# A macaron block with routed experts on eight cores: the second pass's bf16 weight loads move from SyncE's queue to ScalarE's

## The chip, the cores and the metric

The kernel runs on all 8 cores of one Trainium2 chip; each core takes 2048 of the 16384 rows, with a halo of 32 rows on either side for the attention. The metric is the device time of the slowest core in microseconds (us).

## The reference

Three residual layers over `x` of 16384 x 1024, float32: a mixture of experts, a banded attention, and the same mixture again.

```python
def ffn(x, ...):                       # D = H = 1024, E = 15, K = 3
    shared = relu(xt @ sW1 + sb1) @ sW2 + sb2
    probs = softmax(xt @ router_W + router_b)
    top_p, top_i = top_k(probs, K)
    cw = zeros((n, E)).at[arange(n)[:, None], top_i].set(top_p)
    h = relu(einsum('nd,edh->neh', xt, eW1) + eb1)
    ye = einsum('neh,ehd->ned', h, eW2) + eb2
    return shared + einsum('ned,ne->nd', ye, cw)

x = x + 0.5 * ffn(layernorm(x), ...)
x = x + attn(layernorm(x), ...)        # window of 32 rows to either side, 16 heads
x = x + 0.5 * ffn(layernorm(x), ...)
```

## The kernel before

`ffn` (called twice, `ps` = "p1" and "p3") normalizes the core's rows, writes them in bf16 to DRAM (`zd`), routes them, and then works expert by expert: the rows of an expert are gathered from `zd` by index, transposed by TensorE, multiplied with the expert's two 1024 x 1024 matrices and stored as float32 rows in `Yd`. `attention` and `tail` gather those rows again, weight and add them. This change concerns the second pass, "p3", and the first matrices of `tail`.

**Rows of an expert.** In "p3" an expert has room for 640 rows: a main part of 4 blocks of 128 rows and a rest part of one block (`subs3`). TensorE runs `mm1` (L521; its matmuls are L533) on the main part, then `mm2` (L538; L550) block by block, two halves of 512 columns each. By the number of rows that the routing gave, it skips block 3 and the rest part (`skipped`, L509) or computes them; if it skips, it still raises the semaphores that others wait for. Between these steps it transposes the next expert's gathered rows (L659).

**Weights.** The ring has four slots of 2 MB; each matrix is a unit, and unit u goes to slot u mod 4. Experts 4, 8, 11 and 14 (`DIRECT`) are loaded as float32 and cast to bf16 by GpSimd's queue (`issue_w`, L323). All others, and the shared pair of `tail`, have been copied in bf16 to `wb` earlier and are loaded from there by `load_wb` (L302; the DMA is L313), which waits for the copy, then for the last reader of the slot's former unit (`last_user`), and issues one 2 MB DMA.

**SyncE** (`sp_prog`, L1007) does two things in the expert loop of "p3", in one order written by hand: it stores each finished block to `Yd` (L1043, 0.5 MB, after `yev`, which VectorE raises), and at the rest part of expert r it loads expert r + 2's first matrix ahead of the rest part's store (L1038) and its second matrix behind it (L1045). Expert 0's and expert 1's matrices are loaded before the loop.

**VectorE** copies each half of a block's result out of PSUM (L995) into one of two buffers `Ys`; before the first half it waits until the store that last read this buffer, that of two blocks before, has landed. TensorE has three PSUM banks for these halves, so it can be at most three halves ahead of VectorE.

**ScalarE** (`act_prog`, L689) applies the relu to the eight groups of `mm1` (`relu1`, L679; L685): two PSUM banks alternate, so the relu of one group has to be done before TensorE begins the group after the next. It also copies the transposed rows to SBUF (L754). At the rest part it branches: it computes the relus or only raises their semaphores, and then copies one element (L746).

**GpSimd** (`pool_prog`, L1050) asks for the gathers of the expert after the next, and for the float32 matrices of the `DIRECT` experts: the second one at the start of the expert before, the first one at the end of the expert two before.

Of the kernel before, what the change touches and what calls it, by code (L numbers as in the profile page):

```python
# [93 lines left out]
def emit(nc, book):  # L94
# [29 lines left out]
    with es:  # L124
# [99 lines left out]
        xs = [sig(f"x_loaded{i}") for i in range(5)]  # L224
        wl = [sig(f"w_loaded{i}") for i in range(4)]
        wh = [sig(f"wb_loaded{i}") for i in range(4)]
        cvt = [sig(f"wb_written{e}") for e in range(NE)]
        swst = [sig(f"shared_w_written{m}") for m in range(2)]
        mvr = sig("ln_var_ready")
# [55 lines left out]
        def from_wb(tag):  # L285
            return tag[1] in MID.values() or (tag[0] in ("p3", "t") and tag[1] not in DIRECT)

        def pe_need_w(pe, tag):
            u = units[tag]
            if from_wb(tag):  # L290
                pe.wait_ge(*wh[u % 4].at(u))
            else:
                pe.wait_ge(*wl[u % 4].at(u))
# [8 lines left out]
        def load_wb(sy, tag):  # L302
            u = units[tag]
            _, e, m = tag
            if e == "s" or e in MID.values():
                sy.wait_ge(*swst[m - 1].at("end"))
                e = NE
            else:
                sy.wait_ge(*cvt[e].at("end"))
            if u - 4 in last_user:  # L310
                s, key = last_user[u - 4]
                sy.wait_ge(*s.at(key))
            sy.dma_start(ring[:, u % 4].rearrange("p c n -> p (c n)"), wb[e, m - 1]  # L313
                         ).then_inc(*wh[u % 4].up(u, 16))

        def keep_shared(sy, m):

# [15 lines left out]
        def ffn(ps, nch, early, cap, zd, Yd, nblk, subs, load_x, first_w, converted, next_w, split):  # L333
# [345 lines left out]
            def relu1(s, i, again=False):  # L679

                w = P * subs[i][2]
                for dh in range(8):
                    n = hseq[("m1", i, dh)]
                    s.wait_ge(*m1d.at((ps, i, dh)))
                    s.activation(H[:, dh, 0:w], bank[2 + n % 2][:, 0:w], AF.Relu,  # L685
                                 bias=eb1c[:, dh, subs[i][0]:subs[i][0] + 1]
                                 ).then_inc(*(hr.again() if again else hr.up((ps, n))))

            def act_prog(s):  # L689
                cnt = s.alloc_register(f"rows_of_expert_act_{ps}")  # L690
# [6 lines left out]
                for it in seq:  # L697
# [36 lines left out]
                    elif k == "m1":  # L734
                        i = it[1]
                        if split and subs[i][2] == 4:
                            s.reg_load(cnt, nint[0:1, subs[i][0]:subs[i][0] + 1])
                        if subs[i][2] == 4:
                            relu1(s, i)
                        else:  # L740
                            with s.If_lt(cnt, 4 * P + 1):
                                s.wait_ge(*m1d.at((ps, i, 7)))
                                s.nop().then_inc(*hr.up_all([(ps, hseq[("m1", i, dh)]) for dh in range(8)]))
                            with s.Else():
                                relu1(s, i, True)
                            s.copy(cwT[0:1, 2, 0:1], cwb[0:1, 0, 0:1])  # L746
                    elif k == "gt":
                        _, i, b = it
                        n = tseq[it]
                        s.wait_ge(*tdn.at((ps, n)))  # L750
                        if i == 0:
                            s.wait_ge(*idr.at(ps))
                        pt = bankh[n % 2].rearrange("p (c t) -> p c t", t=P)
                        s.copy(xt(i, b), pt).then_inc(*tev.up((ps, n)))  # L754
                    elif k == "bt":
                        j = it[1]
                        n = tseq[("bi", j)]
                        s.wait_ge(*tdn.at((ps, n)))
                        if j >= 2:
                            s.wait_ge(*m2d.at((ps, "bi", j - 2, 1)))  # L760
                        s.copy(cwT[:, j % 2, :], bankh[n % 2][0:16, 0:P]).then_inc(*tev.up((ps, n)))
# [245 lines left out]
            def sp_prog(sy):  # L1007
# [25 lines left out]
                for i in range(nsub):  # L1033
                    r, b0 = subs[i][0:2]
                    if r in mid:
                        load_wb(sy, (ps, mid[r], 1))
                        load_wb(sy, (ps, mid[r], 2))
                    if not load_x and lastsub[r] == i and r + 2 <= NE and r + 2 not in DIRECT:  # L1038
                        load_wb(sy, (ps, r + 2, 1) if r + 2 < NE else ("t", "s", 1))
                    for b in range(subs[i][2]):  # L1040
                        yb = ybn[(i, b)]
                        sy.wait_ge(*yev.at((ps, yseq[("m2", i, b, 1)])))
                        sy.dma_start(Yd[P * (b0 + b):P * (b0 + b + 1), :],  # L1043
                                     Ys[yb % 2]).then_inc(*yst[yb % 2].up((ps, yb), 16))
                    if not load_x and lastsub[r] == i and r + 2 <= NE and r + 2 not in DIRECT:  # L1045
                        load_wb(sy, (ps, r + 2, 2) if r + 2 < NE else ("t", "s", 2))
                for yb in (len(ybn) - 2, len(ybn) - 1):
                    sy.wait_ge(*yst[yb % 2].at((ps, yb)))

# [884 lines left out]
```

## Time and profile before

| what | us |
|---|---|
| three runs | 2015.12, 2036.81 (median), 2086.08 |
| profiled execution | 2011.3 |
| its span (slowest core, core 1) | 2009.8 |
| spans of the eight cores | 1980.3 to 2009.8 |
| TensorE busy in that span | 1654.6 (82%) |

The profile describes one execution. Its page and the answers of its trace are for core 1 unless another core is named. An idle time is put down to what released the engine; "issue" means that the trace shows no releaser. The profiled execution's own time is 1.5 us longer than its span.

### The profile page before, as it was taken

Reading aid. Unit: us, or ns where it says so; the run is one execution under the profiler, and the core shown is the slowest. Engines: PE = TensorE matmul, PEld = TensorE weight load, DVE = VectorE, ACT = ScalarE, POOL = GpSimd, SP = SyncE. Lnnn points to the kernel's source line nnn. Section 1 sums busy time; section 2 is a strip of 40 time slices with the busy share of each in tenths; the row PEclk is TensorE's granted clock in tenths of the full one; section 3 lists DMA queues with packets and bytes.
Section 4 is the critical chain, followed back from the end, with each engine's and each line's share of the span. In section 5 each row is a group of like instructions: output and inputs, shape, how many; then the busy total and the mean of one; then the engine's idle time right before and its main releaser. Section 6 shows DMA issues by size and latency. Waiting matters only on the chain. (4 is left out here: it accounts for less than half of the span.)

```text
span 2009.8 us, 30132 instructions; the slowest of 8 cores (1980.3 to 2009.8 us)
## 1 busy us (share of the span) xinstructions
PE 1654.6 (82%) x10294; PEld 828.5 (41%) x10294; DVE 702.1 (35%) x1323; ACT 748.5 (37%) x1506; POOL 443.7 (22%) x427
## 2 busy tenths in 40 slices
PE   1777989998999771688989998589999988988790
PEld 0434434443444330454455554334444444444340
DVE  4283112111211125345655334373222322221267
ACT  2512222232223211256677677413333433423210
POOL 1002111111111104245453335002120211110253
PEclk9997989999999895798999998699999999999895
DMA  9997999999999989469997789984789796977698
GB/s 248 221 130 135 206 197 234 183 209 197 246 181 209 189 188 212 127 117 147 146 150 118 98 104 192 161 130 136 239 214 303 242 228 217 237 245 165 197 325 285
DMA packets 129121, 387.19 MB, mean 193 GB/s; under 512 B 11093, under 2 KB 11349, under 8 KB 124856
## 3 DMA queue, kind: packets, MB, share of 16 engines
q0 software_dynamic: 94944, 221.39, 64.7%
q1 hardware_dynamic: 31816, 154.94, 22.0%
q10 hardware_dynamic: 2192, 8.65, 1.4%
q8 instruction: 101, 1.65, 0.3%
q14 instruction: 68, 0.56, 0.1%
HBM read 431.80 MB, written 138.02 MB: 284 GB/s over the span
## 5 line engine op out<-in xcount | busy, mean ns | idle before, releaser
L550 PE MATMUL bk<-m,m 128*128 128x512 bf16 x1888 | 439.6, 387 | 24.9 <-DVE m L995 21.4
L533 PE MATMUL bk<-m,m 128*128 128x512 bf16 (+1 forms) x2112 | 439.9, 369 | 15.4 <-issue 9.1
L995 DVE COPY m<-bk 128x512 f32<-128x512 f32 x270 | 181.0, 689 | 452.9 <-PE bk L550 259.1
L533 PEld LDWEIGHTS bk<-m,m 128*128 128x128 bf16 x2112 | 198.3, 99 | 245.4 <-issue 27.9
L550 PEld LDWEIGHTS bk<-m,m 128*128 128x128 bf16 x1888 | 181.6, 99 | 238.8 <-issue 50.0
L685 ACT ACTIVATE m<-bk,m 128x512 bf16<-128x512 f32 (+1 forms) x264 | 173.4, 658 | 275.7 <-PE bk L533 275.0
L754 ACT COPY m<-bk 128x1024 bf16<-128x1024 bf16 x135 | 133.8, 1014 | 270.6 <-PE bk L659 267.8
L1075 POOL DMA_INDIRECT m<-zd,m x105 | 101.6, 967 | 381.9 <-issue 192.7
L1004 DVE TENSOR_TENSOR m<-bk,m 128x512 f32<-128x512 f32 (+1 forms) x66 | 42.2, 685 | 361.2 <-PE bk L675 361.2
L1399 PE MATMUL bk<-m,m 128*128 128x256 bf16 (+1 forms) x1088 | 135.5, 281 | 31.8 <-ACT m L1535 16.1
L1671 POOL TENSOR_TENSOR m<-m,m 128x768 bf16<-128x768 bf16 x64 | 103.4, 1615 | 189.7 <-DVE m L1648 189.7
L1552 ACT ACTIVATE m<-bk,m 128x192 bf16<-128x192 f32 x256 | 104.1, 420 | 76.5 <-DVE m L1641 76.3
L1399 PEld LDWEIGHTS bk<-m,m 128*128 128x128 bf16 x1088 | 101.9, 102 | 55.7 <-issue 35.2
L659 PE MATMUL bk<-m,m 128*128 128x128 bf16 x1080 | 80.4, 223 | 34.2 <-DMA m<-zd,m 30.6
L606 PE MATMUL bk<-m,m 128*128 128x512 bf16 (+1 forms) x448 | 96.1, 370 | 11.3 <-DMA m<-sW 10.4
L330 POOL DMA_DIRECT2D m<-eW x38 | 35.2, 926 | 300.0 <-PE bk L533 163.7
L630 PE MATMUL bk<-m,m 128*128 128x512 bf16 (+1 forms) x400 | 93.0, 386 | 7.1 <-ACT m L732 6.8
L659 PEld LDWEIGHTS bk<-m,m 128*128 128x128 bf16 x1080 | 68.2, 99 | 64.7 <-issue 48.0
L1641 DVE TENSOR_REDUCE m<-bk 128x2 f32<-128x384 f32 x128 | 65.4, 552 | 77.8 <-PE bk L1448 73.0
L1666 POOL DMA_INDIRECT m<-Yd,m x51 | 55.3, 1084 | 137.8 <-DVEq L1585 94.8
L732 ACT ACTIVATE m<-bk,m 128x512 bf16<-128x512 f32 (+1 forms) x56 | 35.6, 639 | 125.6 <-PE bk L606 124.4
L569 PE MATMUL bk<-m,m 128*128 128x128 bf16 (+1 forms) x264 | 26.9, 264 | 66.6 <-ACT m L715 64.8
(170 smaller groups left out, 1677.7 us busy)
## 6 DMA issues: line engine op xcount, KB each, us to landing
m<-eW POOLq DMA_DIRECT2D x38, 2048.0 KB, 29.5
Yd<-m SPq DMA_DIRECT2D x135, 512.0 KB
m<-wb SPq DMA_DIRECT2D x30, 2048.0 KB
wb<-eW POOLq DMA_DIRECT2D x72, 512.0 KB, 10.7
m<-x ACTq DMA_DIRECT2D x4, 2048.0 KB, 23.5
zd<-m SPq DMA_DIRECT2D x32, 256.0 KB, 9.5
wb<-eW POOLq DMA_DIRECT2D x4, 2048.0 KB, 68.5
out<-m SPq DMA_DIRECT2D x16, 512.0 KB
```

What stands on the lines that cost most here:

```text
L533: mm = pe.matmul(bank[2 + n % 2][:, 0:w], wt[:, c, dh * P:(dh + 1) * P], XT[:, c, 0:w] if subs[i][2] == 4 else XT5[:, c, :], start=(c == 0 ...
L550: mm = pe.matmul(ybank[q % 3], H[:, c, b * P:b * P + P], wt[:, c, 512 * n:512 * n + 512], start=(c == 0), stop=(c == DC - 1))
L606: mm = pe.matmul(bank[2 + n % 2][:, 0:w], wt[:, c, dh * P:(dh + 1) * P], zT[:, c, c0:c0 + w], start=(c == 0), stop=(c == DC - 1))
L630: mm = pe.matmul(ybank[q % 3][0:w, :], H[:, c, b * P:b * P + w], wt[:, c, 512 * n:512 * n + 512], start=(c == 0), stop=(c == DC - 1))
L659: mm = pe.transpose(pt[:, c, :], xg[h][:, c * P:(c + 1) * P], ident)
L685: s.activation(H[:, dh, 0:w], bank[2 + n % 2][:, 0:w], AF.Relu, bias=eb1c[:, dh, subs[i][0]:subs[i][0] + 1]).then_inc(*(hr.again() if agai ...
L754: s.copy(xt(i, b), pt).then_inc(*tev.up((ps, n)))
L995: v.tensor_copy(Ys[yb % 2][:, 512 * n:512 * n + 512], ybank[q % 3]).then_inc(*yev.up((ps, q)))
L1075: g.indirect_dma_start(xg[h], None, zd, bass.IndirectOffsetOnAxis(ap=idx[:, b0 + b:b0 + b + 1], axis=0)).then_inc(*gx[h].up((ps, i), 16))
L1399: mm = pe.matmul(bk[:, 0:w], wt[:, c, do * P:(do + 1) * P], zTg[g % 2][:, c, c0:c0 + w], start=(c == 0), stop=(c == DC - 1))
L1552: ins = s.activation(esc[u % 2][:, e, :], sbk(u)[e // 2][:, 192 * (e % 2):192 * (e % 2) + 192], AF.Exp, bias=nmx[u % 2][:, e:e + 1], accum ...
L1671: g.tensor_tensor(out=esc[u % 2], in0=esc[u % 2], in1=ssm[u % 2].unsqueeze(2).broadcast_to((P, 4, 192)), op=ALU.mult).then_inc(*nrm.up(u))
```

## The change

ScalarE issues the 20 bf16 loads of experts 2, 3, 5, 6, 7, 9, 10, 12 and 13 and of `tail`'s shared pair. The first matrix of expert e + 2 is asked for after the rest part's branch and one-element copy of expert e; the second matrix of expert e + 1 after the second relu of expert e. These loads raise semaphores of their own (`wa`), for which TensorE waits. The loads ahead of the loop stay with SyncE, and GpSimd's program is as it was.

```diff
@@ -224,6 +224,7 @@
+        wa = [sig(f"wb_loaded_act{i}") for i in range(4)]
@@ -285,9 +286,14 @@
+        def by_act(tag):
+            return from_wb(tag) and (tag[0] == "t" or tag[0] == "p3" and tag[1] not in ("s", 0, 1))
+
         def pe_need_w(pe, tag):
             u = units[tag]
-            if from_wb(tag):
+            if by_act(tag):
+                pe.wait_ge(*wa[u % 4].at(u))
+            elif from_wb(tag):
                 pe.wait_ge(*wh[u % 4].at(u))
@@ -311,7 +317,7 @@
             sy.dma_start(ring[:, u % 4].rearrange("p c n -> p (c n)"), wb[e, m - 1]
-                         ).then_inc(*wh[u % 4].up(u, 16))
+                         ).then_inc(*(wa if by_act(tag) else wh)[u % 4].up(u, 16))
@@ -685,6 +691,9 @@
                                  ).then_inc(*(hr.again() if again else hr.up((ps, n))))
+                    e = subs[i][0]
+                    if split and subs[i][2] == 4 and dh == 1 and e >= 1 and e + 1 not in DIRECT:
+                        load_wb(s, (ps, e + 1, 2) if e + 1 < NE else ("t", "s", 2))
@@ -744,6 +753,9 @@
                             s.copy(cwT[0:1, 2, 0:1], cwb[0:1, 0, 0:1])
+                            e = subs[i][0]
+                            if e + 2 <= NE and e + 2 not in DIRECT:
+                                load_wb(s, (ps, e + 2, 1) if e + 2 < NE else ("t", "s", 1))
@@ -1035,15 +1047,11 @@
-                    if not load_x and lastsub[r] == i and r + 2 <= NE and r + 2 not in DIRECT:
-                        load_wb(sy, (ps, r + 2, 1) if r + 2 < NE else ("t", "s", 1))
                     for b in range(subs[i][2]):
                         yb = ybn[(i, b)]
                         sy.wait_ge(*yev.at((ps, yseq[("m2", i, b, 1)])))
                         sy.dma_start(Yd[P * (b0 + b):P * (b0 + b + 1), :],
                                      Ys[yb % 2]).then_inc(*yst[yb % 2].up((ps, yb), 16))
-                    if not load_x and lastsub[r] == i and r + 2 <= NE and r + 2 not in DIRECT:
-                        load_wb(sy, (ps, r + 2, 2) if r + 2 < NE else ("t", "s", 2))
```

On SyncE, at the start of the loop (`m2_44` is the ring; `Yd3<-m10_52` and `Yd3<-m11_53` are stores of the two `Ys` buffers; in brackets the semaphores that a DMA waits for). Before:

```order
L313 DMA m2_44<-wb 128x8192 [waits wb_written1,mm2_done]
L1043 DMA Yd3<-m10_52 128x1024 [waits mm2_out]
L1043 DMA Yd3<-m11_53 128x1024 [waits mm2_out]
L1043 DMA Yd3<-m10_52 128x1024 [waits mm2_out]
L1043 DMA Yd3<-m11_53 128x1024 [waits mm2_out]
L313 DMA m2_44<-wb 128x8192 [waits wb_written2,mm1_done]
L1043 DMA Yd3<-m10_52 128x1024 [waits mm2_out]
L313 DMA m2_44<-wb 128x8192 [waits wb_written2,mm2_done]
L1043 DMA Yd3<-m11_53 128x1024 [waits mm2_out]
```

With the change, from the same row on:

```order
L319 DMA m2_44<-wb 128x8192 [waits wb_written1,mm2_done]
L1053 DMA Yd3<-m10_52 128x1024 [waits mm2_out]
L1053 DMA Yd3<-m11_53 128x1024 [waits mm2_out]
L1053 DMA Yd3<-m10_52 128x1024 [waits mm2_out]
L1053 DMA Yd3<-m11_53 128x1024 [waits mm2_out]
L1053 DMA Yd3<-m10_52 128x1024 [waits mm2_out]
L1053 DMA Yd3<-m11_53 128x1024 [waits mm2_out]
```

The loads that wait for expert 2's bf16 copy (`wb_written2`) are gone from between the stores, and so are those of the later experts, `wb_written9` for one, which stood in the same way around expert 7's rest store.

On ScalarE, from expert 7's rest part to expert 8's relus (`m_44` is the ring, `m_51` the relu's output `H`). Before:

```order
L743 NO_OP [waits mm1_done]
L741 UNCONDITIONAL_BRANCH
L685 ACTIVATE m_51<-bk,m_61 128x128 [waits mm1_done] x8
L744 UNCONDITIONAL_BRANCH
L746 COPY m_66<-m_65 1x1
L737 TENSOR_LOAD m_69
L685 ACTIVATE m_51<-bk,m_61 128x512 [waits mm1_done] x8
```

With the change:

```order
L752 NO_OP [waits mm1_done]
L750 UNCONDITIONAL_BRANCH
L691 ACTIVATE m_51<-bk,m_61 128x128 [waits mm1_done] x8
L753 UNCONDITIONAL_BRANCH
L755 COPY m_66<-m_65 1x1
L319 DMA m_44<-wb 128x8192 [waits wb_written9,mm1_done]
L746 TENSOR_LOAD m_69
L691 ACTIVATE m_51<-bk,m_61 128x512 [waits mm1_done] x2
L319 DMA m_44<-wb 128x8192 [waits wb_written9,mm2_done]
L691 ACTIVATE m_51<-bk,m_61 128x512 [waits mm1_done] x6
```

Expert 9's first load now follows the one-element copy, and its second load splits expert 8's eight relus into two and six.

## Rows read from the trace of the kernel before

**Rows 1.** Spans and mean granted clock of the cores

```profile
core 1: 2009.8 us, clock 0.929
core 2: 2006.5 us, clock 0.926
```

**Rows 2.** TensorE's waits, core 1, 1380 to 1905 us: total us, times, longest

```profile
PE bk L550 <- DVE m L995: 10.1, 3, 6.5
PE bk L533 <- issue: 9.1, 3, 3.8
PE bk L659 <- DMA m<-zd,m: 2.1, 3, 1.4
```

**Rows 3.** Timeline of TensorE, core 1: start, us, line [idle before <-releaser]

```profile
1668.02 1.89 PE L550 MATMUL bk<-m,m 128*128 128x512 bf16 x8 [3.12 <-DVE m L995]
...
1775.07 3.57 PE L550 MATMUL bk<-m,m 128*128 128x512 bf16 x8 [6.49 <-DVE m L995]
```

**Rows 4.** Timeline of VectorE, core 1

```profile
1631.85 1.29 DVE L995 COPY m<-bk 128x512 f32<-128x512 f32 x2 [6.96 <-DMA Yd<-m]
...
1667.18 1.29 DVE L995 COPY m<-bk 128x512 f32<-128x512 f32 x2 [7.37 <-DMA Yd<-m]
...
1774.23 1.89 DVE L995 COPY m<-bk 128x512 f32<-128x512 f32 x3 [10.75 <-DMA Yd<-m]
```

**Rows 5.** Timeline of SyncE, core 1: its DMA issues

```profile
1405.68 12.27 SPq L1043 DMA_DIRECT2D Yd<-m  x4
...
1620.61 16.26 SPq L1043 DMA_DIRECT2D Yd<-m  x4
1637.03 0.53 SPq L313 DMA_DIRECT2D m<-wb  x1
...
1644.89 0.37 SPq L313 DMA_DIRECT2D m<-wb  x1
1653.62 17.56 SPq L1043 DMA_DIRECT2D Yd<-m  x4
...
1749.54 0.67 SPq L313 DMA_DIRECT2D m<-wb  x1
1758.56 21.26 SPq L1043 DMA_DIRECT2D Yd<-m  x4
```

**Rows 6.** DMA queues, core 1, 1656 to 1660 us: packets, MB, share of engines

```profile
q1 hardware_dynamic: 62, 0.95, 75.6%
q0 software_dynamic: 63, 0.22, 20.9%
```

**Rows 7.** DMA queues, core 1, 1404 to 1408 us

```profile
q1 hardware_dynamic: 142, 0.52, 33.4%
```

**Rows 8.** DMA queues, core 1, 1620 to 1624 us (SyncE's has no row)

```profile
q0 software_dynamic: 159, 0.41, 100.8%
```

**Rows 9.** Busy time by engine, granted clock (PEclk), DMA share, 1772 to 1776 us

```profile
1772.00:1776.00 4.00, 0.93 (x3) 0.41 (x4) 1.77 (x3) 0.00 (x0) 0.00 (x0) 0.50 0.29 107
```

**Rows 10.** Core 2: TensorE's waits, 1380 to 1905 us; its timeline

```profile
PE bk L550 <- DVE m L995: 5.8, 3, 3.9
...
1773.30 3.57 PE L550 MATMUL bk<-m,m 128*128 128x512 bf16 x8 [3.90 <-DVE m L995]
```

**Rows 11.** DMA issues of SyncE (L313) and ScalarE (L693): ns min/median/max

```profile
L313 SPq DMA_DIRECT2D m<-wb x30: 319/378/1662, 320.1 to 1860.1; - x30
L693 ACTq DMA_DIRECT2D m<-x x4: 438/526/5355, 1.1 to 2.6; - x4
```

**Rows 12.** Timeline of ScalarE, core 1

```profile
1513.23 0.69 ACT L685 ACTIVATE m<-bk,m 128x512 bf16<-128x512 f32 x1 [0.16 <-PE bk L533]
...
1629.96 0.19 ACT L746 COPY m<-m 1x1 bf16<-1x1 bf16 x1
1637.50 0.69 ACT L685 ACTIVATE m<-bk,m 128x512 bf16<-128x512 f32 x1 [1.04 <-PE bk L533]
```

**Rows 13.** DMA queues, core 1, 1644 to 1648 us: GpSimd's

```profile
q0 software_dynamic: 78, 0.25, 22.7%
```

## Prediction

> **What bounds the kernel now.** I read the spans of the cores first [rows 1]: the slowest core ends at 2009.8 us, core 2 only 3.3 us earlier, so core 2 has to be followed too. All edits lie in the second expert pass, from about 1380 to 1892 us of core 1. There I asked what TensorE waited for [rows 2]: in 525 us it idles some 21 us for what this change could touch. 10.1 us stand behind DVE's copies at L995, 9.1 us have no releaser in front of the first layer (L533), 2.1 us go to row gathers. TensorE is therefore the bound of the pass, and the change can give back at most a few waits.
>
> The timeline shows where the 10.1 us are [rows 3]: 6.49 us in expert 11 and 3.12 us in expert 8 (the third wait is what is left of the 10.1, 0.48 us), each before the eighth group of second-layer matmuls of a 4-block expert. DVE tells why [rows 4]: its copy of block 2 began at 1667.18 and 1774.23 us after 7.37 and 10.75 us of waiting for a Yd store, that of block 0, which empties the first of the two Ys buffers. SyncE's rows give the age of those stores [rows 5]: block 0 of expert 8 was asked for at 1653.62, 8.7 us after the 2 MB load of expert 9's second matrix (1644.89); block 0 of expert 11 at 1758.56, 9.0 us after expert 12's second matrix (1749.54). Loads and stores share SyncE's queue, so these 0.5 MB stores stood behind up to 2 MB of load and landed 13.6 and 15.7 us after their request. In 4 us of that time the queue moved 0.95 MB [rows 6], more than a store holds. The loads themselves were late because SyncE asks for them only after the preceding expert's fourth store has been issued, and that had waited for DVE.
>
> **The change part by part.** *Loads leave SyncE's queue.* 20 loads of 2 MB (two each for experts 2, 3, 5, 6, 7, 9, 10, 12, 13 and the shared pair) go to ScalarE's queue; only stores stay on SyncE's in the loop. When must block 0's store land so that TensorE does not stall? In expert 8 TensorE ran on 0.84 us after the copy began (1668.02 against 1667.18) and would have run 3.12 us earlier, so the store must land within 13.6 - 3.1 = 10.4 us; in expert 11, 15.7 - 6.5 = 9.2 us. From below: with no load in flight, a store asked for at 1405.68 is moved in the 4 us window that ends at 1408 (0.52 MB, [rows 7]), some 2.3 us. From above: the store asked for at 1620.61 had only a float32 weight load on GpSimd's queue against it, which took all of the engines at first [rows 8], and released DVE at 1631.85, 11.2 us later. After experts 8 and 11 GpSimd's queue holds row gathers, not float32 weights, and takes 20.9% [rows 6]; that is nearer the quiet row, so I take the stalls as gone: -10.1 us (the 0.48 us with them). At the upper end 0.8 + 2.0 us of the two long ones stay.
>
> *Clock.* The eight matmuls after the 6.49 us stall took 3.57 us, those after the 3.12 us stall 1.89 us [rows 3], and around the long one the granted clock is 0.50, the lower level of 1.2 GHz [rows 9]. Without the stall 3.57 - 1.89 = 1.7 us more come back. Core 1: -10.1 - 1.7 = -11.8 us. Core 2 waits 5.8 us for the same copies and has one such slow group, 3.57 us [rows 10]: -5.8 - 1.7 = -7.5 us.
>
> *ScalarE issues the loads.* Each second-matrix load stands between its second and third relu. An issue of these loads took SyncE 0.378 us in the median, 1.66 us at most [rows 11]; the relus leave 1.04 us idle between two of them [rows 12], which covers the median. Each first-matrix load comes after the one-element copy at L746, just before the first relu. At expert 4 that relu ran from 1513.23 to 1513.92 [rows 12], begun when TensorE's first group was done; TensorE needs it one group of 0.69 + 1.04 = 1.73 us later, near 1514.8: 0.8 us of room. So I cost the 20 issues at nothing; with the cover gone they are 20 x 0.38 = 7.6 us, and below nothing there is no room, since no relu comes earlier. No new wait holds ScalarE: the slot's last reader is one that it or TensorE has already passed, and expert 10's bf16 copy is asked for at the start of the pass.
>
> *Loads start earlier.* In expert 8 the two loads would go out near 1630.2 (ScalarE's copy at 1629.96) and 1638.3 (after the relu at 1637.50 [rows 12]), against 1637.03 and 1644.89 [rows 5]; where SyncE's stores are not late, about when they do now. TensorE's waits with no releaser cannot be shown to be these loads, so I give no gain; if all three were, it would be 9.1 us [rows 2], and if the loads do nothing there, 0.
>
> *GpSimd's queue gets a third competitor.* The gathers behind a float32 load have no slack: TensorE waited 2.1 us for them [rows 2]. I take 2 us more on each core, between 0 and the 18.3 us of the slow rival below; nearer 0, since the same bytes are asked for and in expert 8 the loads are out of the way sooner.
>
> Sum: core 1 2009.8 - 11.8 + 2.0 = 2000.0, core 2 2006.5 - 7.5 + 2.0 = 2001.0, so core 2 is the last: -8.8 us. With the 1.5 us outside the span, 2011.3 becomes 2002.5 us. The profiled execution lies below the shown runs: they are 2015.12, 2036.81 (median) and 2086.08 us. The same -8.8 us from the three lower readings gives 2002.5, 2006.3 and 2028.0; I forecast the middle one, 2006 us, a gain of 0.4%. A measurement of this kernel can tell about 2% from no change, so by that measure I expect "the same".
>
> **The rivals.** *A: another queue is no other road.* Stores wait because the sixteen DMA engines are full, whatever queue the bytes are on. For it: while the store of 1620.61 starved there was no load at all on its queue [rows 8]. Against it: in the two stalls that count the queue itself moved 0.95 MB in 4 us, 75.6% of the engines, so it was not starved but busy with load [rows 6]. Then -0, at the profiled level 2011.3 us. The Trainium skill ("DMA: Bandwidth & Descriptors", section "Issuing engines are not separate DMA queues") speaks for this rival: transfers run on the same 16 engines whichever engine starts them, and starting from several saves only the sequencer's issue time. By it the time would be 2011.3 us.
>
> *B: GpSimd's queue pays, slower.* It carries the float32 matrix and, behind it, the gathers, in order. Without a load beside it it moved 0.41 MB in 4 us [rows 8], beside one 0.25 MB [rows 13]. If the bf16 loads go out 6.8 us earlier at experts 4, 8 and 11 (as 1630.2 is against 1637.03), it loses 0.16 MB x 6.8/4 = 0.27 MB, which at 0.25 MB per 4 us takes 4.4 us to make up; TensorE waits for that at L659 or in front of L550, and gets 1.7 us of low clock behind it, as after the long stall. Three places: 18.3 us, against the 11.8 us won: +6.5, or 2017.8 us. It turns the sign from 3.9 us lost at each place. For it: the waits at L659 are there already, so there is no slack. Against it: in expert 4 and 11 SyncE's loads are late by less, and a load that starts earlier also ends earlier, so part of the bytes is only moved about.
>
> *C: ScalarE blocks.* At the start the longest of four 2 MB issues on ScalarE took 5.36 us [rows 11]. If all 20 did, less the 1.04 us of cover, 20 x 4.3 = 86 us, minus 11.8: about 2086 us. Against: that was with three others unfinished, here at most one is, and SyncE's never exceeded 1.66 us.
>
> *D: nothing moves.* That the loads do not leave the queue is excluded by the rows of the order.
>
> **How the numbers follow.** Forecast 0.62, A 0.20, B 0.13, C 0.02, a gain beyond the sum 0.03. The low end takes in the 9.1 us of waits without releaser and no cost for gathers: 2002.5 - 9.1 - 2.0 = 1991.4, put at 1991. The high end is the shown median with nothing gained, 2037, which also holds A, and B at the level of the fastest run shown (2015.1 + 6.5 = 2021.6). Of the cases only C passes 2% to the slow side; with the spread of the runs shown, 0.04 slower, 0.03 faster, 0.93 within 2%.
>
> **What would show it.** Right: SyncE's loop has stores alone, ScalarE's queue some 42 MB more; TensorE's wait on L995's copies falls from 10.1 us to under 3 us on core 1 and the 3.57 us group there is gone; relu groups keep their 1.04 us gaps; the waits for gathers stay under 5 us. A: DVE's wait for Yd stores in experts 8 and 11 stays near 7 and 10 us. B: the waits at L659 and in front of the float32 experts' L550 grow past 6 us in all. C: ScalarE's issues last over 2 us. The forecast is wrong if the slowest span is under 1989 or over 2011 us at a like clock.

## The result and the profile after

| kernel | median, us | lowest to highest | runs |
|---|---|---|---|
| before, beside the change | 2023.28 | 2015.12 to 2142.12 | 10 |
| the change | 2051.04 | 2033.65 to 2122.33 | 10 |

The ratio is 1.0127, 95% interval [1.0077, 1.0177]: the change makes the kernel slower by 1.3%, some 28 us at the medians, where 0.4% faster was forecast. The ratios, here and below, leave out executions in a slower state that any kernel can fall into, so they need not be the quotient of the medians printed beside them, which count every run. In the profiled execution of the change cores 0 and 1 have single waits of 6.7 to 19.1 us in the tail (L1742, L1757) that no other core has, and nothing here shows their cause; so the two traces are compared on core 4, which has none. Its spans, before and after:

```profile
core 4: 1980.3 us, clock 0.925
```

```profile
core 4: 2006.0 us, clock 0.919
```

The lines moved: `mm1` is L539 now (L533), `mm2` L556 (L550), the gather transposes L665 (L659), the bias matmuls that open a pass of `mm2` L681 (L675), VectorE's copy L1007 (L995), the relu L691 (L685), the bf16 load L319 (L313), the store L1053 (L1043).

**What TensorE waits for.** Core 4 in the second pass, before; then the same with the change. A row is what it waits for: total us, times, longest, as in [rows 2].

```profile
PE bk L550 <- DVE m L995: 11.9, 3, 8.0
PE bk L533 <- issue: 11.1, 4, 3.7
```

```profile
PE bk L665 <- DMA m<-zd,m: 19.1, 3, 7.0
PE bk L539 <- issue: 10.5, 4, 3.3
...
PE bk L681 <- DVE m L1007: 7.6, 3, 4.1
PE bk L556 <- DMA m<-eW: 5.1, 1, 5.1
```

The wait that the change was to remove is gone from L550's place, 11.9 us. In its stead there are 19.1 us for row gathers, 7.6 us for VectorE at the bias matmul, and 5.1 us for a float32 matrix. The timeline of TensorE, core 4, with the change gives the places: one gather stall each in experts 4, 8 and 11, one float32 stall in expert 14.

```profile
1525.38 1.01 PE L665 MATMUL bk<-m,m 128*128 128x128 bf16 x8 [6.36 <-DMA m<-zd,m]
...
1617.09 3.62 PE L556 MATMUL bk<-m,m 128*128 128x512 bf16 x16
...
1656.02 1.01 PE L665 MATMUL bk<-m,m 128*128 128x128 bf16 x8 [5.70 <-DMA m<-zd,m]
...
1750.28 0.37 PE L681 MATMUL bk<-m,m 16*128 16x512 bf16 x1 [4.07 <-DVE m L1007]
...
1758.49 1.01 PE L665 MATMUL bk<-m,m 128*128 128x128 bf16 x8 [7.05 <-DMA m<-zd,m]
1759.30 5.96 PE L556 MATMUL bk<-m,m 128*128 128x512 bf16 x15
...
1871.49 16.73 PE L556 MATMUL bk<-m,m 128*128 128x512 bf16 x64 [5.05 <-DMA m<-eW]
```

The 4.07 us at L681 are the old store wait in a new place: VectorE's copy ahead of it waited 11.27 us for a `Yd` store (its timeline, core 4), much like the 10.75 us of [rows 4].

```profile
1749.44 1.29 DVE L1007 COPY m<-bk 128x512 f32<-128x512 f32 x2 [11.27 <-DMA Yd<-m]
```

The third cost is the clock: behind the 7.05 us stall 15 matmuls took 5.96 us, 0.40 us each, against 3.62 us for 16 of the same kind at 1617.09, 0.23 us each; the granted clock there is 0.50, the lower of its two levels, 1.2 GHz (core 4, columns as in [rows 9]).

```profile
1758.00:1762.00 4.00, 3.51 (x15) 1.86 (x16) 0.00 (x0) 1.01 (x1) 0.94 (x1) 0.50 0.82 261
```

The other cores show the same. In this table TensorE's idle rows from 1370 to 1970 us are added up by what released them, each number a mean over the eight cores, in brackets the least and the most; "sum" holds all of them except the tail's, also those without a releaser (9.4 us before, 8.3 with the change).

| kernel | gathers | DVE (stores) | float32 matrix | relus and ScalarE's copies | sum |
|---|---|---|---|---|---|
| before | 2.2 [0 to 6.8] | 12.4 [6.5 to 21.1] | 0.0 | 8.1 | 32.1 |
| the change | 20.3 [16.6 to 26.1] | 10.3 [3.8 to 17.2] | 4.7 [1.4 to 6.9] | 7.8 | 51.4 |

So 19.3 us of waits were added, of which 18.1 are gathers; on core 4 the sum went from 28.9 to 48.3, 19.4 us of its 25.7. Of the rest, 2.7 us stand ahead of the pass, whose first matmul began at 1378.76 us before and at 1381.45 now, and 4.6 are slower matmuls: from there to the tail TensorE was busy for 457.0 us at a mean granted clock of 0.97 before, and for 461.5 us at 0.95 with the change (the tail gave 1.2 us back). The three gather stalls stand in experts 4, 8 and 11 on every core.

**Why the gathers are late.** They stand behind the float32 matrix on GpSimd's queue (q0). DMA queues of core 4 with the change, 1644 to 1648 us, in expert 8 (packets, MB, share of the engines; q10 is ScalarE's queue, q1 SyncE's):

```profile
q10 hardware_dynamic: 61, 0.85, 66.4%
q0 software_dynamic: 56, 0.12, 21.6%
q1 hardware_dynamic: 63, 0.20, 13.3%
```

The three queues move the same number of packets, 56 to 63, but not the same bytes. The page of the whole span says how large a packet is: ScalarE's queue had 2192 packets before and has 5072 now, 2880 more for 20 loads.

```profile
q10 hardware_dynamic: 2192, 8.65, 1.4%
```

```profile
q10 hardware_dynamic: 5072, 50.60, 7.3%
```

That is 144 a load, 14.6 KB each on the mean: as many as 128 pieces of 16 KB (one for each partition's row of the 2 MB) and 16 small ones would make. GpSimd's queue moved 2.1 KB a packet here. Turns that are equal in packets therefore gave the queue with the large packets two thirds of the engines. The Trainium skill ("DMA: Bandwidth & Descriptors", section "Queues, rings and completion order") states this rule: an engine takes its queues in turn, a packet at a time. The trace agrees, with 61, 56 and 63 packets. The same was there to be read before the change, in [rows 6]: 62 packets against 63, 0.95 MB against 0.22.

With no load beside it q0 moved 0.41 MB in 4 us [rows 8], beside one SyncE load 0.25 [rows 13], here 0.12. Through 1636 to 1652 us it stayed at 0.11 to 0.16 MB a window.

Such a rate was there before the change too, beside SyncE's load alone (core 4, 1636 to 1640 us).

```profile
q1 hardware_dynamic: 53, 0.84, 61.2%
q0 software_dynamic: 39, 0.14, 31.9%
```

But by then expert 8's second float32 matrix had landed, and only gathers were still to come. GpSimd asked for that matrix at 1611.12 us before and at 1618.54 with the change; its rows among the DMA issues of core 4, before and then with the change, end with the us from issue to landing.

```profile
m<-eW POOLq DMA_DIRECT2D x1, 2048.0 KB, 21.3
```

```profile
m<-eW POOLq DMA_DIRECT2D x1, 2048.0 KB, 35.9
```

So it landed at 1632.4 us before the change, and at 1654.4 us with it, with expert 9's gathers behind it. On the other cores whose trace has the landing it took 21.3 to 27.2 us before and 36.9 to 41.2 with the change. What the change added is above all time in which the loads run beside the matrix; the rate was as low with two queues (0.14 MB) as with three (0.11 to 0.16).

**When the loads begin.** In both kernels TensorE waits for no releaser ahead of expert 8's first group, which gives a mark to count from. TensorE on core 4, before, and SyncE's issue of the load:

```profile
1625.61 16.54 PE L533 MATMUL bk<-m,m 128*128 128x512 bf16 x64 [3.69 <-issue]
```

```profile
1628.90 1.43 SPq L313 DMA_DIRECT2D m<-wb  x1
```

With the change, TensorE and ScalarE's two issues:

```profile
1632.45 16.78 PE L539 MATMUL bk<-m,m 128*128 128x512 bf16 x64 [3.10 <-issue]
```

```profile
1629.79 0.34 ACTq L319 DMA_DIRECT2D m<-wb  x1
...
1639.10 0.33 ACTq L319 DMA_DIRECT2D m<-wb  x1
```

The first load is asked for 3.3 us after the mark before and 2.7 us ahead of it now: 6.0 us earlier, as the rival "GpSimd's queue pays" had it (6.8). And it meets nothing on its queue, where SyncE's load stood behind stores: before, q0 still moved 0.64 and 0.57 MB in the two windows after SyncE's request, while q1 had 127 and 176 packets of 3.9 and 4.7 KB on the mean, so hardly any of them a load's: some 10 of the 176, if the rest were 4 KB (an estimate from 0.82 MB; core 4, 1628 to 1632 and 1632 to 1636 us).

```profile
q0 software_dynamic: 262, 0.64, 72.7%
q1 hardware_dynamic: 127, 0.50, 31.8%
```

```profile
q1 hardware_dynamic: 176, 0.82, 61.5%
q0 software_dynamic: 177, 0.57, 47.4%
```

So SyncE's single queue acted as a brake that helped. A store that starved beside the float32 matrix held back the load behind it until that matrix had nearly gone through: it landed 3.5 us after SyncE asked for the load.

### The profile page after: what moved, and what is told of

It is laid out like the page before. It is cut to its first block and busy times, and to the rows that moved or that the text cites. A ratio compares the mean times of both kernels' runs of the same rounds, so it can differ in the third digit from the quotient of the medians.

```text
span 2070.3 us, 30132 instructions; the slowest of 8 cores (1995.1 to 2070.3 us)
## 1 busy us (share of the span) xinstructions
PE 1667.3 (81%) x10294; PEld 835.3 (40%) x10294; DVE 697.5 (34%) x1323; ACT 749.8 (36%) x1506; POOL 449.5 (22%) x427
## 3 DMA queue, kind: packets, MB, share of 16 engines
q10 hardware_dynamic: 5072, 50.60, 7.3%
## 5 line engine op out<-in xcount | busy, mean ns | idle before, releaser
L556 PE MATMUL bk<-m,m 128*128 128x512 bf16 x1888 | 442.4, 390 | 11.9 <-DMA m<-eW 4.6
L539 PE MATMUL bk<-m,m 128*128 128x512 bf16 (+1 forms) x2112 | 437.8, 368 | 11.4 <-issue 5.6
L1007 DVE COPY m<-bk 128x512 f32<-128x512 f32 x270 | 181.5, 689 | 500.5 <-PE bk L556 292.5
L539 PEld LDWEIGHTS bk<-m,m 128*128 128x128 bf16 x2112 | 198.1, 98 | 239.4 <-issue 20.8
L556 PEld LDWEIGHTS bk<-m,m 128*128 128x128 bf16 x1888 | 183.3, 100 | 228.1 <-issue 40.6
L691 ACT ACTIVATE m<-bk,m 128x512 bf16<-128x512 f32 (+1 forms) x264 | 173.4, 658 | 268.3 <-PE bk L539 267.5
L1016 DVE TENSOR_TENSOR m<-bk,m 128x512 f32<-128x512 f32 (+1 forms) x66 | 42.2, 684 | 335.8 <-PE bk L681 335.8
L665 PE MATMUL bk<-m,m 128*128 128x128 bf16 x1080 | 82.0, 225 | 64.6 <-DMA m<-zd,m 62.3
L665 PEld LDWEIGHTS bk<-m,m 128*128 128x128 bf16 x1080 | 69.3, 100 | 94.9 <-issue 78.3
## 6 DMA issues: line engine op xcount, KB each, us to landing
m<-eW POOLq DMA_DIRECT2D x38, 2048.0 KB, 32.1
m<-wb ACTq DMA_DIRECT2D x20, 2048.0 KB, 11.2
```

Of the source, the lines that this page charges most:

```text
L539: mm = pe.matmul(bank[2 + n % 2][:, 0:w], wt[:, c, dh * P:(dh + 1) * P], XT[:, c, 0:w] if subs[i][2] == 4 else XT5[:, c, :], start=(c == 0 ...
L556: mm = pe.matmul(ybank[q % 3], H[:, c, b * P:b * P + P], wt[:, c, 512 * n:512 * n + 512], start=(c == 0), stop=(c == DC - 1))
L665: mm = pe.transpose(pt[:, c, :], xg[h][:, c * P:(c + 1) * P], ident)
L1007: v.tensor_copy(Ys[yb % 2][:, 512 * n:512 * n + 512], ybank[q % 3]).then_inc(*yev.up((ps, q)))
```

## The experiments

Two theories were set against each other at first. T1: the three queues take turns packet by packet, and the 16 KB packets of the loads starve the gathers. T2: only the early request does the harm. T3 and T4 are told in the expectations. Each verdict is a ratio to the kernel before, run on the same chip; the table of waits for all of them stands at the end of this section.

**e1_2k: the change with loads in pieces of 2 KB.** Each load becomes two DMAs, of the even and the odd 2 KB chunks of every partition's row.

```diff
-            sy.dma_start(ring[:, u % 4].rearrange("p c n -> p (c n)"), wb[e, m - 1]
-                         ).then_inc(*(wa if by_act(tag) else wh)[u % 4].up(u, 16))
+            to = ring[:, u % 4].rearrange("p (a q r) n -> p a q r n", q=2, r=1)
+            fr = wb[e, m - 1].rearrange("p (a q r n) -> p a q r n", q=2, r=1, n=D)
+            for q in range(2):
+                sy.dma_start(to[:, :, q], fr[:, :, q]).then_inc(*(wa if by_act(tag) else wh)[u % 4].up(u, 16))
```

> The changed kernel with every load from the bf16 copy cut into pieces of 2 KB (even and odd chunks, two DMAs of 1 MB in place of one of 2 MB); order and queues as in the change. Theory T1 (the DMA engines take the three queues in turn, packet by packet, and a load's 16 KB packets take 60 to 65% of their time, so row gathers and the float32 matrix on GpSimd's queue come late): gather waits of TensorE in the second pass fall from some 17 to 26 us to under 8 us per core, time 2005 to 2025 us. Rival T2 (not the packets but the early request is what hurts): gather waits stay over 14 us, time near the change's, 2035 to 2060. Rival T3 (too many bytes around the float32 experts, whatever the sharing): waits move to another line, sum unchanged, 2035 to 2060.

2033.77 us against 2024.98, ratio 1.0026 [0.9986, 1.0066]: no loss is measured any more, and the gather waits are gone, 0.7 us; the time lies above the 2005 to 2025 us expected. T2 had over 14 us of gather waits here, so the early request is not the only cause. DMA queues of core 4 in the 4 us after expert 8's second load was asked for, 1645 to 1649 us:

```profile
q0 software_dynamic: 168, 0.52, 43.5%
q10 hardware_dynamic: 172, 0.34, 27.5%
q1 hardware_dynamic: 123, 0.44, 27.4%
```

Packets are as equal as before between q0 and q10, but now GpSimd's queue has the most bytes. What was not wanted came on ScalarE: an issue took up to 10.5 us (core 7) where the 16 KB loads took 0.37 at most, and TensorE waited for relus (core 6: its issues, ns least/median/most, then its longest wait).

```profile
L322 ACTq DMA_DIRECT2D m<-wb x40: 525/628/9187, 1431.6 to 1858.2; - x40
```

```profile
PE bk L541 <- ACT m L693: 12.6, 9, 7.7
```

**e2_late: the change with later requests.** 16 KB pieces; ScalarE asks for the first matrix of expert e + 1 after the eighth relu of expert e, and for the second after it has copied the last gathered block of expert e + 1.

```diff
-                    if split and subs[i][2] == 4 and dh == 1 and e >= 1 and e + 1 not in DIRECT:
-                        load_wb(s, (ps, e + 1, 2) if e + 1 < NE else ("t", "s", 2))
+                    if split and subs[i][2] == 4 and dh == 7 and e >= 1 and e + 1 not in DIRECT:
+                        load_wb(s, (ps, e + 1, 1) if e + 1 < NE else ("t", "s", 1))
...
+                        if split and subs[i][2] == 4 and b == 3 and e >= 2 and e not in DIRECT:
+                            load_wb(s, (ps, e, 2))
...
```

The old first-matrix load behind the one-element copy is taken out, and for the shared pair both loads follow expert 14's eighth relu.

> The changed kernel with ScalarE asking later: the first matrix of expert e + 1 after the eighth relu of expert e, the second after the copy of the last transposed block; 16 KB packets and queues as in the change. T1: by then the float32 matrix and most gathers have landed, so gather waits fall to under 8 us per core; stores of blocks 0 to 3 now share with the loads, up to 10 us of waits there; time 2010 to 2035. T2: the same fall, time 2005 to 2030. T3: no fall of the sum, 2035 to 2060.

2032.71 us, ratio 0.9976 [0.9929, 1.0023], gather waits 1.6 us with 16 KB pieces. So large packets do harm only while GpSimd's queue still holds its matrix; the time of the request is the second half of the cause. The store waits did not shrink: 14.3 us, where up to 10 were expected and 12.4 were there before.

**e3_f32_sp: only the loads away from the float32 experts on ScalarE.** Experts 5, 9, 12 and the shared pair go back to SyncE, to their old places; 2, 3, 6, 7, 10 and 13 stay with ScalarE.

```diff
-            return from_wb(tag) and (tag[0] == "t" or tag[0] == "p3" and tag[1] not in ("s", 0, 1))
+            return from_wb(tag) and (tag[0] == "p3" and tag[1] not in ("s", 0, 1) and tag[1] - 1 not in DIRECT)
...
```

> One part of the change alone: the loads of experts 5, 9, 12 and of the shared pair, which fall beside a float32 expert, go back to SyncE at their old places; those of experts 2, 3, 6, 7, 10, 13 stay with ScalarE. T1 and T2: the cost sits beside the float32 experts only, so gather waits return to 2 to 7 us and the time to that of the kernel before, ratio 0.995 to 1.005. T3: the same. A cost of ScalarE issuing as such would leave half of the loss: ratio 1.005 to 1.01.

2017.32 us, ratio 0.9983 [0.994, 1.0025]; gather waits 1.0 us, store waits 12.0, as good as before. The loss sits with the eight loads of the experts right behind a float32 one and of the shared pair behind expert 14.

**e4_before_2k: the kernel before with 2 KB pieces**, the edit of e1_2k in SyncE's loads.

> The kernel before with all 30 of its bf16 loads cut into 2 KB pieces on SyncE's queue. T1: gathers beside a load get a larger share, but stores stand behind loads that now take longer: TensorE's wait on the copies of L995 grows from 6 to 21 us to 15 to 30, gather waits go to zero; ratio 1.000 to 1.015. If only the share of the queues counts and not the order in them, ratio under 1.000. T2 and T3: ratio 0.995 to 1.005.

2032.1 us, ratio 1.0015 [0.9968, 1.0062]. No gather waits at all, but store waits of 18.6 us in place of 12.4, as expected: on core 4 a store took 8.0 us from issue to landing in the median, 5.8 before. That the loads ahead of it, in smaller packets, now take longer beside q0 fits this, but no run parts it.

**e5_4k and e8_8k: the dose.** The edit of e1_2k with `r=2` (4 KB), and one whose two DMAs take the first and the second half of every row (8 KB).

> The changed kernel with every bf16 load cut into pieces of 4 KB (two DMAs of 1 MB), as large as a store's. Theory T1 (turns by packet): GpSimd's queue gets about a fifth of the bytes in a three-way turn (2 of 2 + 4 + 4 KB) where the change gives it a tenth (2 of 2 + 4 + 16), so gather waits come to 1 to 8 us per core, between those of 2 KB (0 to 3) and of 16 KB (17 to 26). Half as many descriptors as with 2 KB, so no issue of ScalarE longer than 3 us, where the 2 KB one had one of 9.2 us; time 2000 to 2022, ratio 0.99 to 1.002. Rival T4 (2 KB helped because its longer issues delayed the loads): gather waits over 10 us, ratio over 1.006.

> The same with pieces of 8 KB. T1: GpSimd's queue gets 2 of 2 + 4 + 8 KB, a seventh; gather waits 5 to 15 us per core, ratio 1.002 to 1.010. T4: the issues are as in the 4 KB kernel, so the waits are too, whatever they are.

4 KB: 2052.37 us against 2046.92, ratio 1.0027 [0.9975, 1.008], just above what was expected. 8 KB: 2058.82, ratio 1.0042 [0.9998, 1.0086]. The ratios alone do not order the sizes; the waits do: gathers 0.7, 7.0, 17.6 and 20.3 us for 2, 4, 8 and 16 KB. The 8 KB figure missed its expectation of 5 to 15 us, so the waits do not fall in step with the piece. ScalarE's issues were short with 4 KB (at most 1.7 us), so the gathers were not spared by issues that came late. DMA queues of core 4 in expert 8 soon after the second load's request, 8 KB (1652 to 1656 us) and 4 KB (1654 to 1658 us):

```profile
q10 hardware_dynamic: 92, 0.62, 49.2%
q0 software_dynamic: 95, 0.19, 32.4%
q1 hardware_dynamic: 94, 0.35, 23.4%
```

```profile
q0 software_dynamic: 134, 0.38, 41.2%
q10 hardware_dynamic: 133, 0.48, 35.3%
q1 hardware_dynamic: 122, 0.43, 27.3%
```

92, 95 and 94 packets, and 134, 133 and 122: equal turns each time, with GpSimd's bytes in 4 us going from 0.12 (16 KB) over 0.19 (8 KB) to 0.38 MB (4 KB) and 0.52 (2 KB). Part of that rise is GpSimd's own packet, 2.0 to 2.1 KB in the first two windows, 2.8 and 3.1 in the others.

**e6_sp_first: the kernel before, with SyncE's loads one store earlier.** One queue and 16 KB, but the first matrix goes ahead of the last main store, the second ahead of the rest store.

```diff
+                        if ahead and lastsub[r] == i + 1 and b == 3:
+                            load_wb(sy, (ps, r + 2, 1) if r + 2 < NE else ("t", "s", 1))
+                        if ahead and lastsub[r] == i:
+                            load_wb(sy, (ps, r + 2, 2) if r + 2 < NE else ("t", "s", 2))
                         sy.wait_ge(*yev.at((ps, yseq[("m2", i, b, 1)])))
...
```

The two loads at their old places are taken out.

> The kernel before with SyncE's loads moved one store ahead in its own order: the first matrix before the store of the fourth block, the second before the rest part's store; one queue, 16 KB packets, no third queue. If an early start of the large packets is enough (T2, and T1 in part, since a load then takes its turns against the float32 matrix at once): gather waits 8 to 20 us per core, and stores wait behind loads as well, DVE waits 10 to 25; ratio 1.005 to 1.02. If it needs the third queue: gather waits stay under 7 us, ratio 0.998 to 1.006.

2049.61 us against 2046.92, ratio 1.0014 [0.9971, 1.0058], gather waits 8.6 us: the waits just reach what was expected if an early start is enough (8 to 20), while the ratio lies where a third queue was held to be needed and the store waits, 8.7 us, below the 10 to 25 expected. An earlier request on the shared queue brings under half of the change's gather waits. In expert 8 on core 4 the two loads were asked for 0.3 and 3.5 us after the mark; before it was 3.3 and 9.7, with ScalarE 2.7 ahead of it and 6.7 after it. So the first came 3.0 us later than ScalarE's and the second 3.1 us earlier, and both still stood behind stores. How much of the rest is the queue of its own and how much the start of the first load, this run does not part.

**e7_4k_late: 4 KB pieces and the late requests of e2_late**, meant to beat both kernels.

> The 4 KB pieces together with the late requests (first matrix after the eighth relu, second after the last block's copy). T1: gathers wait as in the late kernel (0 to 7 us) or less, and the stores, which there met 16 KB packets (12 to 24 us of waits on DVE's copies), get equal turns: 3 to 10 us; ratio 0.985 to 0.998. If the late loads are too late instead: waits in front of the first layer (L533's matmuls, no releaser) grow beyond 20 us and the ratio is over 1.0.

It missed: 2064.77 us, ratio 1.0068 [1.002, 1.0116]. The gathers waited 1.6 us, but TensorE now waited for the bf16 loads themselves, 7.8 us on the mean of the cores (2.4 to 17.9), which no other kernel has: in small pieces the late loads come too late. That is the larger part of the 12.1 us by which the sum of waits grew. DVE's copies took 16.2, 3.8 more than before; that the late loads meet the stores of the next expert is the likely reason, not a shown one. On core 4 there were also 3.0 us for a float32 first matrix.

**e9_2k_spread: 2 KB pieces, the second matrix's two DMAs after the fourth and the seventh relu.**

```diff
-                    if split and subs[i][2] == 4 and dh == 1 and e >= 1 and e + 1 not in DIRECT:
-                        load_wb(s, (ps, e + 1, 2) if e + 1 < NE else ("t", "s", 2))
+                    if split and subs[i][2] == 4 and dh in (3, 6) and e >= 1 and e + 1 not in DIRECT:
+                        load_wb(s, (ps, e + 1, 2) if e + 1 < NE else ("t", "s", 2), (dh // 6,))
...
```

> The change with its loads in pieces of 2 KB (two DMAs of 1 MB each), and the second matrix's two DMAs after the fourth and the seventh relu instead of both after the second. In the earlier run with 2 KB pieces ScalarE's issue of a second matrix behind an unfinished first one lasted up to 10 us, and TensorE waited 10.5 to 18.4 us for relus (7.8 us with 16 KB loads). If a full queue is what blocks ScalarE: no issue over 2 us, waits for relus 7 to 9 us, for gathers under 3 us, and a ratio to the kernel before of 0.992 to 0.999. If the number of descriptors blocks it whatever is in flight: issues still last 3 to 10 us, relu waits stay over 10 us, ratio 0.998 to 1.006.

2034.07 us against 2031.37, ratio 1.0009 [0.997, 1.0048]; the point lies just above what was expected. The issues are short, at most 2.9 us on one core (2 were expected) and 1.4 on the seven others, with as many pieces as in e1_2k: their number in itself did not hold ScalarE up. The unfinished loads ahead are the likely reason, which no run isolates. Waits for ScalarE fell from 14.6 to 9.3 us. With gathers 2.2 and DVE 8.3 the sum of waits is 29.6 us, 2.5 less than before, too little to measure.

**e10_after_eighth and e11_before_eighth: nearly no float32 second matrix.** Of the second matrices of experts 4, 8, 11 and 14 only an eighth is loaded in the second pass, and the products use what the slot held; once on the change, once on the kernel before.

```diff
+            nc8 = 1 if tag[0] == "p3" and tag[1] in DIRECT and tag[2] == 2 else 8
-            g.dma_start(ring[:, u % 4], src.rearrange("(c p) n -> p c n", p=P)).then_inc(*wl[u % 4].up(u, 16))
+            g.dma_start(ring[:, u % 4][:, 0:nc8], src.rearrange("(c p) n -> p c n", p=P)[:, 0:nc8]
+                        ).then_inc(*wl[u % 4].up(u, 16))
```

> Leaves out seven eighths of the second matrix of experts 4, 8, 11 and 14 in the second pass (0.5 MB of 4 MB loaded as float32); the products use what the slot held. Otherwise the change. If the gathers wait because they stand behind that matrix on GpSimd's queue, which gets its turns packet by packet: waits for gathers fall from 20.3 us (mean over the cores) to under 5 us, float32 waits to 0, and the time is no longer above that of the kernel before with the same work left out (difference between -1.2% and +0.3%). If the gathers are slow beside a load whatever stands before them: they stay over 10 us.

> The kernel before with the same seven eighths of the second float32 matrices left out. Waits for gathers 0 to 2 us, waits for DVE's copies 5 to 12 us (12.4 before), since the 4 MB matrix no longer starves the stores; ratio to the kernel before 0.985 to 0.998. Beside it the run of the change with the same cut is read.

The change with an eighth of that matrix: 1996.62 us, ratio 0.9845 [0.979, 0.9899]. The kernel before with an eighth of it: 2004.1 us, ratio 0.9898 [0.9827, 0.9969]; the two cannot be told apart. The gather waits are 0.0 on all sixteen cores, with 16 KB loads on a queue of their own in the one: the gathers are late only behind that matrix. And the expectation of 5 to 12 us of store waits in e11 missed: they are 0.7 us, although the 2 MB loads stand ahead of the stores in SyncE's queue exactly as before. So the old stall also came from the float32 matrices, not from the order in SyncE's queue alone. VectorE's own waits for stores tell what the second queue does to them, core 4, e11 and then e10:

```profile
DVE m L997 <- DMA Yd<-m: 34.4, 23, 5.3
```

```profile
DVE m L1009 <- DMA Yd<-m: 87.6, 24, 11.2
```

It is so on every core: 23.8 to 42.2 us in e11, 55.9 to 97.1 in e10. With little on GpSimd's queue, stores that share the engines with a load on another queue kept VectorE waiting longer, not shorter; here it hides under TensorE (1.3 us of waits).

The waits of all kernels, as in the table above:

| kernel | gathers | DVE (stores) | float32 matrix | ScalarE | sum | ratio |
|---|---|---|---|---|---|---|
| before | 2.2 | 12.4 | 0.0 | 8.1 | 32.1 | 1 |
| the change, 16 KB | 20.3 | 10.3 | 4.7 | 7.8 | 51.4 | 1.0127 |
| e8_8k | 17.6 | 3.6 | 4.2 | 9.4 | 44.2 | 1.0042 |
| e5_4k | 7.0 | 9.5 | 1.3 | 10.1 | 37.7 | 1.0027 |
| e1_2k | 0.7 | 6.7 | 0.1 | 14.6 | 31.4 | 1.0026 |
| e9_2k_spread | 2.2 | 8.3 | 0.0 | 9.3 | 29.6 | 1.0009 |
| e2_late | 1.6 | 14.3 | 0.0 | 7.5 | 34.7 | 0.9976 |
| e7_4k_late | 1.6 | 16.2 | 0.7 | 9.4 | 44.2 | 1.0068 |
| e3_f32_sp | 1.0 | 12.0 | 0.0 | 8.5 | 31.5 | 0.9983 |
| e4_before_2k | 0.0 | 18.6 | 0.0 | 8.0 | 36.6 | 1.0015 |
| e6_sp_first | 8.6 | 8.7 | 0.0 | 9.3 | 36.4 | 1.0014 |
| e10_after_eighth | 0.0 | 1.3 | 0.0 | 8.9 | 16.2 | 0.9845 |
| e11_before_eighth | 0.0 | 0.7 | 0.0 | 8.6 | 14.4 | 0.9898 |

The sums hold the waits without a releaser too, and e7's the 7.8 us for bf16 loads. They go with the ratios: 19.3 us more waits are 1.0% of the time for the change, 12.1 us 0.6% for e8_8k and e7_4k_late, 5.6 us 0.3% for e5_4k, each within the ratio's interval. No version with the full computation is shown faster than the kernel before. The waits come from one profiled execution each, the ratios from four to twelve runs, and the runs are on three chips; differences of a few us in the sum are within what that leaves open.

## Why the prediction was wrong

**The step that failed is "GpSimd's queue gets a third competitor".** It was given 2.0 us, between 0 and 18.3, and the low end was taken because the same bytes are asked for. The gathers cost 18.1 us more on the mean of the cores and the float32 matrix 4.7. The argument went by bytes, while the engines share by packets: the loads' 16 KB packets got 66.4% of the engines and GpSimd's queue 0.11 to 0.16 MB per 4 us for 16 us, about half of the 0.25 MB that the slow rival had counted with. A load on SyncE's queue had pressed it as far before, to 0.14 MB, but after the matrix had landed; so what the step missed is that the loads would now run beside the matrix, which took 35.9 us in place of 21.3 on core 4, more than the number of queues. The loss was named as rival B, with the right places (experts 4, 8 and 11), the right waits (L659's place, over 6 us) and the right cause (loads 6 us earlier). Its size was 4.4 us at each place; measured were 5.7 to 7.05 on core 4. Its "against", that a load which starts earlier also ends earlier, fails for this reason: while the loads run, the matrix ahead of the gathers gets about a third of what it moves alone (0.11 to 0.16 MB against 0.41 in 4 us), and the gathers are needed at a fixed point of TensorE's work.

**"Loads leave SyncE's queue", −10.1 us, was mis-sized.** The stalls did leave the place where they were read, 11.9 us at L550 on core 4 and the 10.1 us on core 1. But DVE's waits for stores did not fall with them, and TensorE met them at the bias matmul, 7.6 us on core 4. VectorE's rows of core 4, before and then with the change (on the mean of the cores 96.8 and 107.2 us):

```profile
DVE m L995 <- DMA Yd<-m: 92.6, 26, 10.3
```

```profile
DVE m L1007 <- DMA Yd<-m: 100.4, 22, 13.3
```

Over the cores the gain is 12.4 − 10.3 = 2.1 us. The quiet row, 2.3 us for a store, was the wrong one to be near to: beside a load on another queue SyncE's queue moved 0.20 MB in 4 us, so a 0.5 MB store takes some 10 us (0.5 / 0.20 x 4, an estimate), at the upper bound of 11.2. The reading under it, that stores waited because loads stood ahead of them, held only half: e11 leaves the loads there and the stall is gone.

**The clock term** was to come back with the stalls, −1.7 us, and was instead lost again behind the new ones: 5.96 us for 15 matmuls, where 15 x 0.23 would be 3.4, and 4.6 us more of busy time over core 4's pass.

**"Loads start earlier", 0,** was right in that no wait without releaser went (11.1 to 10.5 us on core 4) and wrong in being harmless.

**"ScalarE issues the loads", 0,** was right. The issues took 0.33 us in the median and 0.37 at most (core 4), and the waits for ScalarE went from 8.1 to 7.8 us. Rival C did not appear in this kernel; it did, in small, in e1_2k.

```profile
L319 ACTq DMA_DIRECT2D m<-wb x20: 326/332/366, 1412.3 to 1852.1; - x20
```

**Rival A, nothing gained and nothing lost,** was no better than the forecast. The Trainium skill's sentence ("DMA: Bandwidth & Descriptors", section "Issuing engines are not separate DMA queues"), that several issuing engines save only issue time, stood behind its 2011.3 us; here the move cost 1.3%. The engines are the same sixteen, as the sentence has it: the three queues' shares above add up to 101.3% of them. But who is on which queue decided how they were shared.

What stays open: how much of the change's gather waits needs the queue of its own and how much only the earlier start, since e6_sp_first moved the first load by less than ScalarE did, the second by more, and left both behind stores.

## What to carry to other kernels

Before a transfer is moved to another queue, divide MB by packets for every queue in the stretch where they meet: here the queues got equal packets while all had work, so the one with the largest pieces got most of the engines, and those with small ones (gathers, stores, float32 rows) waited. Ask also for how long they will meet. A wait in one queue can be what keeps two others apart in time; look for what the delayed transfer would run into if it were punctual. When a stall is put down to an order within a queue, take the other load away (as e11_before_eighth does) before the order is changed.

## What the runs showed of the hardware

Three queues on one core moved 61, 56 and 63 packets in 4 us while their bytes were 0.85, 0.12 and 0.20 MB, and it stayed so for 8 KB (92, 95, 94) and 4 KB pieces (133, 134, 122); with 2 KB pieces two of them did (172, 168) and SyncE's had 123. ScalarE's issue of a 1 MB load of 2 KB pieces lasted 0.53 to 0.63 us as a rule, but up to 10.5 us in e1_2k. On core 6 the two issues of 1527.67 us took 9.75 us together, 3.7 us after the first matrix had been asked for, in expert 4; those of 1567.81, 3.3 us after theirs, took 1.56, so the spacing alone does not decide it. With the requests spread out no issue was over 3 us.
